# Fused cross-attention with three-way bfloat16 splits: projections led by one more round, and the copies of the maxima issued from ScalarE's DMA queue

**Trace summary.** One profiled execution on the slowest core, in us unless ns is written; L12 is line 12 of the kernel. 1 busy time (PEld: TensorE's weight loads), 2 busy tenths in 40 slices (PEclk: granted clock), 3 DMA queues, 4 the chain that ended last, 5 costly groups with the idle time before them and its releaser, 6 DMA issues.

```text
span 459.2 us, 7708 instructions
## 1 busy us (share of the span) xinstructions
PE 247.1 (54%) x2978; PEld 190.3 (41%) x2978; DVE 192.0 (42%) x316; ACT 155.4 (34%) x308; POOL 149.5 (33%) x227
## 2 busy tenths in 40 slices
PE   3300360771097309850987078806881788788453
PEld 0100230450066206640676047704770577678443
DVE  1100350432054406660486037623762386376552
ACT  2200220462055504550356025713461247362200
POOL 2700300130014401661155306450636026446632
PEclk9999999985578657995799669976996699899797
DMA  5314412161106110611062106210421020200000
GB/s 162 113 47 135 118 68 65 41 167 51 62 26 181 56 66 23 184 57 65 13 197 74 59 21 190 83 56 25 138 76 60 9 61 3 65 9 26 0 23 23
DMA packets 28752, 33.27 MB, mean 72 GB/s; under 512 B 3420, under 2 KB 25004, under 8 KB 27180
## 3 DMA queue, kind: packets, MB, share of 16 engines
q1 hardware_dynamic: 28572, 32.79, 23.2%
q10 hardware_dynamic: 144, 0.00, 0.0%
HBM read 23.96 MB, written 8.41 MB: 70 GB/s over the span
## 4 chain that ended last, share of the span: by engine, by line
PE 30%; issue 24%; DMA 20%; SPq 12%; POOL 6%; ACT 4%; DVE 4%; POOLq 0%; ACTq 0%; DVEq 0%
DMA qst<-mTs 10%; PE ps_tok L636 7%; DMA k_scr<-k 6%; PE ps_prep L616 3%; SPq L304 3%; PE ps_s L661 3%; PE ps_prep L591 3%; DMA kst<-k_scr 2%; PE ps_b L551 2%; SPq L292 2%; SPq L279 2%; PE ps_l L661 2%; PE ps_a L570 2%; PE ps_s L654 2%; PE ps_prep L605 2%
## 5 line engine op out<-in xcount | busy, mean ns | idle before, releaser
L893 DVE TENSOR_REDUCE negm<-ps_a 128x8 f32<-128x1024 f32 x64 | 78.2, 1222 | 163.8 <-PE ps_a L570 163.8
L777 ACT ACTIVATE probs<-ps_b 128x1024 f32<-128x1024 f32 x64 | 65.3, 1021 | 83.7 <-PE ps_b L551 83.7
L570 PE MATMUL ps_a<-kst,qst 49*128 49x128 bf16 x512 | 29.3, 242 | 119.2 <-issue 70.5
L570 PEld LDWEIGHTS ps_a<-kst,qst 49*128 49x128 bf16 x512 | 19.3, 106 | 124.5 <-issue 85.9
L427 POOL TENSOR_TENSOR q<-rq,q 128x512 bf16<-128x512 f32 x8 | 9.3, 1158 | 131.7 <-ACT q L797 131.4
L551 PE MATMUL ps_b<-qst,kst 51*128 51x128 bf16 x512 | 27.2, 230 | 32.0 <-DMA qst<-mTs 30.0
L636 PE MATMUL ps_tok<-probs,vpad 128*32 128x128 f32 x1024 | 39.6, 319 | 3.3 <-DVE y L980 3.2
L636 PEld LDWEIGHTS ps_tok<-probs,vpad 128*32 128x32 f32 x1024 | 33.8, 130 | 13.7 <-issue 12.4
L793 ACT ACTIVATE q<-ps_prep,cols 128x512 bf16<-128x512 f32 x8 | 5.5, 685 | 82.9 <-PE ps_prep L591 82.9
L551 PEld LDWEIGHTS ps_b<-qst,kst 51*128 51x128 bf16 x512 | 15.5, 98 | 42.9 <-DMA qst<-mTs 31.3
L661 PE MATMUL ps_l<-kv,onehot 128*128 128x128 f32 x192 | 29.0, 290 | 6.9 <-DVE prod L927 6.0
(11 more groups left out here) (96 smaller groups left out, 469.1 us busy)
## 6 DMA issues: line engine op xcount, KB each, us to landing
q_scr<-q SPq DMA_DIRECT2D x24, 128.0 KB, 1.9
qst<-q_scr SPq DMA_DIRECT2D x16, 192.0 KB
k_scr<-k SPq DMA_DIRECT2D x24, 128.0 KB, 5.0
kst<-k_scr SPq DMA_DIRECT2D x16, 192.0 KB
xT<-in_xT_dram SPq DMA_DIRECT2D x8, 256.0 KB, 3.3
cT<-in_ctxT_dram SPq DMA_DIRECT2D x8, 256.0 KB, 3.8
qst<-q_scr SPq DMA_DIRECT2D x16, 128.0 KB
kst<-k_scr SPq DMA_DIRECT2D x16, 128.0 KB
```

The lines of the kernel that those rows point to most:

```text
L570: last = nc.tensor.matmul(ps_a[:, 512 * e + (t % 4) * P:512 * e + (t % 4 + 1) * P], qst[p][rows, t, at:at + S], kst[p][rows, t, at:at + S] ...
L777: act.activation(probs[b % 3][:, 1024 * c:1024 * (c + 1)], ps_b[:, :], ACT.Exp, scale=SCALE).then_inc(exp_ok, 1)
L893: nc.vector.tensor_reduce(negm[j % 2][:, b % 2, :, 4 * c:4 * c + 4], ps_a[:, :].rearrange("p (e t k) -> p e t k", e=2, t=4), AX.X, ALU.max ...
```

**Starting point.**

| what | value |
|---|---|
| median of three runs | 461.32 us (458.88 to 462.62) |
| the profiled execution | 461.37 us, its span 459.2 us |
| mean granted TensorE clock | 0.842 of full speed |
| busy share PE, DVE, ACT, POOL | 54%, 42%, 34%, 33% |
| transfers | 33.27 MB, 72 GB/s on average |

**Task.**

```
# layer 0: full cross-attention of x (32,128,128) on ctx (32,128,128)
q, k, v = split(x @ Wq.T + bq), split(ctx @ Wk.T + bk), split(ctx @ Wv.T + bv)
attn = softmax(where(mask == 0, -1e9, q @ k.T / sqrt(8)))
x = layernorm((attn @ v) @ Wo.T + bo + x) * gamma + beta
# layer 1: a token looks at the three context positions around its index
q = split(rmsnorm(x, gq) @ Wq1.T);  kn = rmsnorm(ctx, gkv)
w = where(|pos - idx| <= 1, relu(q @ k1.T / sqrt(8))**2, 0)
out = x + ((w / max(sum(w), 1e-6)) @ v1) @ Wo1.T
```

**Change tried.**

- `prep_slot` becomes `(-16, -12)` for the first two groups and `8 g - 24` after that: 8 steps earlier for the groups from 2 on. The reads of these groups come 8 (q) and 9 (k) steps after the start, that is 8 and 7 steps ahead of the first scores. The writes stand closer together (steps 0 and 1 for q, 2 and 3 for k).
- The loads of `xT`, `cT` and `keepb` move with the preparation, and stand in steps of their own.
- The four transfers of `max_rows` are issued by ACT, right behind the copy to `mTs`, for which ACT waits.
- The twelve transfers of constant rows, and the loads of `wrest`, `rows_bc` and `gb`, are issued by ACT at the start, ahead of its first activation.
- For the first two groups `project_k` writes `ps_tok` instead of `ps_prep`, so it needs not wait for q's pieces. A small product for the bias (`c0`) moves to the bank `ps_s`.

```diff
-        return (-16, -11)[g] if g < 2 else 8 * g - 16
+        return (-16, -12)[g] if g < 2 else 8 * g - 24
...
+                    if at == 8 and g >= 2:
+                        read_q(g)
+                    if at == 9 and g >= 2:
+                        read_k(g)
+                        mask_rows(g)
...
-                if u == 0 or u == 4:
-                    j = 2 * G + 1 + u // 4
-                    if 0 <= j < NP:
-                        max_rows(j)
...
+                for g in range(2, NG):
+                    if n == 8 * g - 31:
+                        load_x(g)
+                    if n == 8 * g - 27:
+                        load_c(g)
+                        load_keep(g)
...
+            act.wait_ge(ones_ok, 1)
+            for p in range(3):
+                for at in (0, HALF):
+                    act.dma_start(qst[p][at + MASK_ROW:at + MASK_ROW + 1, :, :],
+                                  ones[0:1, None, :].to_broadcast([1, T, GT])).then_inc(ones_in, 16)
+                    act.dma_start(kst[p][at + M_ROW:at + M_ROW + 2, :, :],
+                                  ones[0:2, None, :].to_broadcast([2, T, GT])).then_inc(ones_in, 16)
...
+            def max_rows(j):
+                g, at = j // 2, 2 * S * (j % 2)
+                if j % 2 == 0 and g >= 3:
+                    act.wait_ge(b_ps, 8 * (g - 2))
+                for i in range(2):
+                    for e in range(2):
+                        row = HALF * e + M_ROW + i
+                        lo = 2 * T * i + T * e
+                        act.dma_start(qst[g % 3][row:row + 1, :, at:at + 2 * S], mTs[j % 2][lo:lo + T, :]).then_inc(m_st[j % 2], 16)
...
                         act.activation(mTs[j % 2][:, :], ps_l[0:4 * T, 0:2 * P], ACT.Copy).then_inc(m_ok, 1)
+                        act.wait_ge(m_ok, j + 1)
+                        max_rows(j)
```

More of the change, by code:

```diff
@@ L287, in mask_rows @@
                                  flat_of(mrow_scr, g)[:, None, :].to_broadcast([1, T, GT])).then_inc(k_st[g % 3], 16)
[L289 to L304, removed]
+            sp.dma_start(mask_ld[:, :], mask).then_inc(mask_in, 16)
             sp.dma_start(wqk[:, :, :], w_qk).then_inc(wqk_in, 16)
             load_x(0)
-            sp.dma_start(mask_ld[:, :], mask).then_inc(mask_in, 16)
             load_c(0)
@@ L360, in step @@
[L360 to L371, removed]
@@ L385, in step @@
[L385 to L392, removed]
+                if n == -12:
+                    sp.wait_ge(idx32_ok, 1)
+                    sp.dma_start(idx_scr, idx32[:, :]).then_inc(idx_wr, 16)
@@ new lines, in step @@
+                for g in range(2, NG):
[4 more added lines that the diff above has]
+                        load_keep(g)
+                if u == 5 and is_group(G + 2):
+                    load_cg(G + 2)
+                if u == 6 and is_group(G):
+                    load_xres(G)
+                if u == 2 and is_group(G - 1):
+                    if G == 1:
+                        sp.wait_ge(idx_wr, 16)
+                    load_idx(G - 1)
@@ L394, in _ @@
+                if u == 3 and is_group(G - 3):
+                    sp.wait_ge(out_ok, G - 2)
+                    sp.dma_start(rows_of(out, G - 3), outg[(G - 3) % 2][:, :, :]).then_inc(out_stored[(G - 3) % 2], 16)
             for n in range(FIRST, LAST):
@@ L594, in project_k @@
                 pe.wait_ge(c_in[g % 3], 16 * (g // 3 + 1))
-                pe.wait_ge(q_r, g + 1)
-                nc.tensor.matmul(ps_prep[:, :], wqk[:, 1, :], cT[g % 3][:, :], start=True, stop=True).then_inc(k_ps, 1)
+                if g >= 2:
+                    pe.wait_ge(q_r, g + 1)
+                else:
+                    need(pe, k_f, g)
+                k_bank = ps_tok if g < 2 else ps_prep
+                nc.tensor.matmul(k_bank[:, :], wqk[:, 1, :], cT[g % 3][:, :], start=True, stop=True).then_inc(k_ps, 1)
             def project_v(g, G):
@@ L674, in select_k @@
                     need(pe, out_ok, g)
+                    if g == 0:
+                        pe.wait_ge(c0_ok, 1)
                 else:
@@ L691, in step @@
                 scores_qk(n + 2 * LEAD)
-                if n == -10:
+                if n == -9:
                     pe.wait_ge(bv_ok, 1)
                     pe.wait_ge(wt_ok, 1)
-                    nc.tensor.matmul(ps_tok[:, 0:P], bv_rep[:, :], woT, start=True, stop=True).then_inc(c0_ps, 1)
+                    nc.tensor.matmul(ps_s[:, 0:P], bv_rep[:, :], woT, start=True, stop=True).then_inc(c0_ps, 1)
                 for g in range(NG):
```

64 lines of the change are left out of this document (23 added, 41 removed).

**Predicted.** Bound taken: waits for reads through DRAM. Span 459.2 less 83.7 (reads), 15.0 (maxima), 17.4 (clock), 4 (start), plus 9 (POOL) and 35.6 (ACT) is 383.7; forecast 386 us, range 358 to 425.

**After the run.** Change in run time: -15.4%.

The changed kernel takes 391.19 us (median of four runs, 387.8 to 396.5) against 461.31 before: a ratio of 0.846, with an interval of 0.837 to 0.855. A second comparison on another occasion gave 391.35 and 0.835 (0.827 to 0.843). Medians are of all runs, ratios and their intervals of the fast runs alone, since some runs of a kernel come out slow, over 1.5% above its fastest. Kernels are also measured on different occasions, on which the kernel before had medians of 461.31, 465.83 (experiments 1 to 4), 467.30 (5 to 8) and 465.61 (9 and 10), so differences of a few us between medians of different occasions say little; the ratios are each to the kernel before on the same occasion. Forecast were 386, between 358 and 425. The profiled execution took 387.8 us, its span 385.6; forecast was a span of 383.7.

A forecast was written before the change was run, and what follows sets the result against it.

The forecast's parts named there:

- the reads: At the turns of rounds: reads issued a round earlier are hidden, so PE's stalls of 83.7 us all go.
- the maxima: At the turns: with the maxima on ACT's queue, PE's waits behind q's reads go, 15.0 us.
- the start: Before the rounds: SP's queue free of constant rows, first score of group 1 at 79 instead of 83, 4 us gained.
- the clock's term: After the stalls at the turns: six restarts of PE at the low clock go, 2.9 us each, 17.4 us.
- the length of a full round: Rounds 2 to 6: 29.8 us from the template plus 5.5 for ACT's issues, 35.3 us.
- the first half of ACT's issues: First half of a round: issues delay exponentials and padded values, and the whole 2.7 us reach PE.
- rival 2: In the rounds: SP's queue becomes the bound, 12 to 25 us more, say 405 us; chance 0.18.
- ACT's issues: Both halves of a round: four issues of maxima cost 2.7 us each time, 5.5 us a round, 35.6 us altogether.
- 1.8 us of POOL in the open: At the turns: POOL's late split of the maxima holds PE 1.8 us in five rounds, adding 9 us.
- Rival 1: In the rounds: ACT's issues cost little, a third or less of the price, 362 us, or 350 with none; chance 0.17.
- Rival 3: In the rounds: ACT's issues held about 20 us while reads fill the queue, slower than before, 498 us; chance 0.04.
- Rival 4: At the turns: the lead doesn't work, another wait holds the reads back and the stalls stay, 478 us; chance 0.04.

The follow-up runs named there:

- experiments 1 to 4: Maxima issued from ACT alone, kernel before: 475.89 us. On the changed kernel: maxima back on SP 371.00, ACT's issues doubled 423.21, halved 377.35.
- 5 to 8: Changed kernel again: 391.35 us; kernel before with k's pieces by halves: 426.06; lead_only with k and q reads re-laid: 348.60; lead_only with POOL's one-hot row earlier: 360.76.
- 9 and 10: lead_only with re-laid k and q reads and POOL's one-hot row earlier: 335.36 us; the same with POOL's square of x1 behind the split: 330.63 us.
- experiment 1: Kernel before, with only the maxima's four copies moved to ACT and the old lead of the reads kept: 475.89 us, ratio 1.020.
- lead_only: Changed kernel with the maxima's four copies issued from SP again, the other parts of the change kept: 371.00 us, ratio 0.796.
- experiment 8: lead_only with POOL's one-hot row made in step 4 instead of 7 and the index load a round earlier: 360.76 us, ratio 0.774.

**Why the prediction held, point by point.**

The number held. Of its parts the reads, the maxima and the start held; the clock's term, the length of a full round and the first half of ACT's issues did not, and they nearly cancel.

**The reads.** Right. All stalls of the earlier trace rows are gone, and experiment 1 shows that moving the maxima doesn't remove them. After the first score of group 1, at 78.76, PE waits for them no more: the two sets were in time, and the queue did not become the bound (rival 2). The moved loads, which I put at nothing, cost little: PE waits 5.5 us for `xT`, in two places, against 4.2 before.

**The maxima.** They left the turns, as forecast. I had them go because ACT's queue is served beside SP's, and the start shows that it is. In one queue, before, the maxima were issued at 71.36, behind k's reads of 67.72, and came last: PE waited for them until 82.86, and then for k's reads no more. In two queues, k's reads were issued at 63.30 and the maxima from ACT at 65.88, and the maxima came first; PE then waited another 4.68 us for the reads (named issue, as in the earlier trace rows):

```profile
73.47 0.61 PE L513 MATMUL ps_b<-qst,kst 51*128 51x128 bf16 x8 [3.62 <-DMA qst<-mTs]
...
78.76 0.61 PE L532 MATMUL ps_a<-kst,qst 49*128 49x128 bf16 x8 [4.68 <-issue]
```

The other statement of the Trainium skill in the prediction (DMA: Bandwidth & Descriptors, the section on issuing engines), that a second issuer saves only issue time, is not borne out here: as the prediction reads it, they would have waited behind k's reads. But in the rounds most of the 15.0 did not need the second queue: with the lead alone and the maxima on SP, 6.8 are left. ACT's queue buys those and some of the start: the second second-kind score stands at 82.37 instead of 86.86 in `lead_only`.

**ACT's issues.** 35.6 us were forecast. The 20 us between `lead_only` and the changed kernel are a balance: the 6.8 and the 4.5 us just named are gains of ACT's queue within it. With both put back the issues cost some 31 us, an estimate, and a part of that is clock, for PE is busy for 153.0 us in the six rounds and for 143.6 in `lead_only`, with the same work. Each group of four cost what I took (2.6 to 2.9 us). The second half came nearly as worked out: PE waits 1.80 for the exponential and 1.53 for the rows, instead of nothing and 0.66, so 2.7. A wait for DVE right behind the rows, 0.51 us, goes in return:

```profile
228.23 0.94 PE L638 MATMUL ps_l<-kv,onehot 128*128 128x128 f32 x6 [0.51 <-DVE prod L919]
```

That is a row of `lead_only`. From 235.74 the next two scores take 8.44 us, and their likes in `lead_only` 6.47, so 2.0 remain. The first half is the step that failed. I had all of its 2.7 us reach PE by way of the padded values, with PE's waits for these grown to 3 us and more. They did not grow:

```profile
PE ps_prep L582 <- ACT vpad L843: 12.8, 8, 2.0
```

Before it was 13.9 us in eight times. In rounds 3 and 4 the first half costs nothing: from 217.87 the next two scores come after 4.66 and 3.42 us, exactly as they did before. I had taken round 2 as template, in which PE does not yet do the output projection of a group (L654 before) in step 1; from round 3 on that covers the held exponential, but for half a microsecond in the last rounds. In round 2 PE waits for it, 1.56 us of the 2.7:

```profile
152.05 0.40 PE L513 MATMUL ps_b<-qst,kst 51*128 51x128 bf16 x8 [1.56 <-ACT probs L765]
```

So a full round pays not 5.5 us but 3.0 (34.31 against 31.31), and of these only 2.0 are ACT's. The other 1.1 lie between 225.95 and 235.74, which is 9.79 us against 8.64; there PE ran for a while at the lower clock, its score taking 0.61 us instead of 0.40:

```profile
231.03 0.61 PE L513 MATMUL ps_b<-qst,kst 51*128 51x128 bf16 x8
```

**POOL and the length of a round.** I had 1.8 us of POOL in the open and a round of 29.8 without ACT. For the round of the template, round 2, that was good: it takes 30.04 in `lead_only`. The later ones take 31.2 to 31.3, for the same reason as above: with the output projection in it, the first interval between scores is 4.66 to 5.0 us and not 3.39. In a full round this miss of 1.5 us and ACT's of 2.5 go against each other, and 34.3 came for the 35.3 forecast. PE's wait for POOL's split, 2.4 us at a turn, is the same in both kernels (12.1 and 12.2 us in all); experiment 8 shows that it is real: moving 1.57 us of POOL's work away took 10 us.

**The clock.** This term failed. I booked 17.4 us for restarts at the low clock. The turns do run at full clock now (1.10 and 1.96 us in the rows above, against 2.07 and 3.64 in the earlier trace rows), and the rounds 2 to 5 have a granted clock of 0.91 to 0.95 where they had 0.78 to 0.85. But the rounds 0 and 1 gained little or nothing (0.61 and 0.79, before 0.67 and 0.70), and there are low-clock stretches in the middle of later ones. In windows (length, busy by engine, granted clock, DMA share, GB/s), rounds 0, 1 and 4 of after:

```profile
80.00:114.00 34.00, 25.97 (x288) 16.76 (x288) 13.28 (x14) 15.39 (x30) 5.49 (x9) 0.60 0.37 125
114.00:147.00 33.00, 23.30 (x318) 17.77 (x313) 16.24 (x26) 18.30 (x37) 13.47 (x18) 0.79 0.36 114
...
218.00:252.00 34.00, 25.79 (x369) 21.61 (x366) 22.74 (x38) 18.36 (x37) 17.97 (x27) 0.95 0.29 99
```

In the six rounds of the table PE's busy time is 153.0 us after 157.1: 4 us came back for the 17.4 booked. Over the whole span it is 248.7 after 247.1, at a mean granted clock of 0.811 after 0.842, the stretch before the rounds having fallen from 1.00 to 0.59. That mean is of one execution: two others of the changed kernel had 0.905 and 0.906 and took 393.3 and 389.1 us, no less than the 387.8 of this one.

**The sum.** In the six rounds the clock's term was too generous by some 13 us, if PE's busy time is taken for it. The waits for reads and maxima went in full, so POOL and ACT together were too dear there by some 8, and in the end by another 3. That the forecast is off by only 1.4% is in part luck.

**The start.** Right in its steps: k's reads of group 1 were forecast at 64 and issued at 63.30, its first score at 79 and stood at 78.8; the stretch is shorter by 3.8 us for 4. The maxima on ACT are needed for this: in `lead_only` the first score of group 1 stands at 83.96, no earlier than before.

**The rivals.** Rival 1 (ACT's issues cost little, 362) is true only in the first half of rounds 3 and later. Rival 3 (ACT held by SP's full queue) is refuted: SP's issues do get longer, up to 4.9 us for one, but the longest of ACT's 64 issues of maxima was 0.81. Rival 4 did not come.

**What to carry to other kernels.**

A round trip through memory that is issued a few steps ahead of its use can be given a whole round more; here PE then waited for it no more. Count the steps from the moment when its buffer is free. Moving small transfers to a compute engine's queue is paid in that engine's order: ask who waits for the instruction right behind, and try first whether the lead alone has not already hidden them. A template round must be one in which every engine does all that it does later: here the template lacked a piece of PE's work, so rounds came out too short by it, and an ACT wait was priced that this work covers. And when two kernels differ by a cost and a benefit, as `lead_only` and the changed one do, the difference of their times is the balance and not the cost.

**What the runs showed of the hardware.**

- A transfer's time depended on the form of its row list: from first issue to use, the same 768 KB of k took 14.5 us as 3 x 8, 2 x 8 and 8 rows, with the 16 DMA engines busy by a share of 0.11 to 0.36, and 8.9 us as 24, 16 and 8, with a share of 0.7 and more.
- Small transfers from ACT's queue passed large ones of SP's: issued 2.6 us behind k's reads, they had landed when the reads had not, and PE used them 5.3 us earlier. In one queue, issued 3.6 us behind, they landed last.
- Four issues of 1 x 8 x 256 elements into the stack took ACT 2.6 to 2.9 us, four of the same bytes into a contiguous tensor in DRAM 1.5 to 2.0 (the first four 2.7): the price of an issue depends on the destination. Whether on its form or on its memory, these runs don't separate.
- In the changed kernel single issues on SP, whose median was 0.43 us for these loads and writes, took up to 4.9 us, and the 64 issues of maxima on ACT at most 0.81.
- Executions of one kernel differed in mean granted clock, and their times did not follow: 387.8 us at 0.811 and 389.1 at 0.906 for the changed kernel, 371.6 at 0.921 and 370.4 at 0.814 for `lead_only`. What sets it stays open.
